# Quantisation of the feed-forward weight tiles, residual load and head-step stack of a fused attention block: three pieces of the schedule moved

## The chip, the cores and the metric

One core of a Trainium2 chip runs the kernel. The metric is the device time of one execution in microseconds (us), as the median of several runs. Engines are named as the profile names them: PE (matmuls and transposes), DVE (VectorE), ACT (ScalarE), POOL (GpSimd) and SP (SyncE, which issues DMAs here). SPq and ACTq are DMA issues of SP and of ACT.

## The reference

The input x is 4 batches of 512 tokens with 512 features, in float32. The block computes

```python
x = x + attention(layernorm(x), w_qkv, w_out, q_gamma, k_gamma)   # 16 heads of 32, causal, rotary
x = x + quant_dequant(layernorm(x)) @ quant_dequant(w_ffn).T
# quant_dequant: blocks of 128 elements, s = max|x| / 448, float8_e4m3(x / s) * s
```

Queries and keys are normalised per head (mean of squares, times gamma) before the rotary embedding.

## The kernel before, in words

Each batch's attention is worked in four **steps** of four heads, so there are 16 steps, s = 4b + hg for batch b and head group hg. Every float32 product is made of three matmuls on a high and a low part ("hi", "lo"). A step has these pieces, and each engine's program is written out by hand so that pieces of neighbouring steps interleave:

- `project` (L479 to L481, PE): queries, keys and values of step s + 2, in 16 chunks of three matmuls; ACT copies them out (`copy_qkv`, L943 and L944) and squares them (L948).
- Root mean squares and rotary parts for step s + 2: DVE sums the squares (L1251), POOL multiplies by cosine (L1691) and sine (`sin_part`, L338, four pieces), takes the power -1/2 (L1682) and multiplies (L1699), and DVE adds the two rotary parts (`rotated`, L1258).
- `transpose_qk` (L494, PE) for step s + 1; ACT copies the high part (`qk_hi`, L960), DVE makes the low part (`qk_lo`, L1265), and 24 DMAs of 64 KB put both into the **stack** of that step (`stack_rows`, L345). SP issues them, 8 queries hi, 8 keys hi, 4 queries lo, 4 keys lo. For steps 0 and 1 SP issues twelve and ACT twelve.
- `scores` (L509, PE) in 11 units, into two banks in turn; DVE takes the maximum of each unit (`row_max`, L1276), and a unit waits for the maximum of two units before. Unit 0 also waits for the stack.
- The 16 x 128 maxima are transposed (L516), negated by ACT and sent by a small DMA as the shift row (`shift_row`, L1035 and L1037). Then `t_scores` (L528, L533) makes transposed scores in 10 units, ACT takes the exponential (L968), and `attend` (L553) sums values (pv) and denominators (dn). DVE normalises (`normalise`, L1286 to L1295) in the step after, and ACT and POOL split the result (L972, L1713).

The output projection of a batch (`out_proj`) stands in the first two steps of the next batch, its feed-forward part in the third and fourth. The feed-forward weight has four 128-row tiles. A tile goes through `wffn_scale` (five DVE operations, L1303 to L1312: maximum, scale, its reciprocal, quotient, exponent bits), `wffn_round` (four, L1314 and L1365 to L1369), four transposes on PE (`transpose_wffn`, L597), the high part on ACT (`wffn_split_hi`, L988) and the low part on DVE (`wffn_split`, L1376). Tiles 0 to 2 are staged in the buffer `x1`, tile 3 in `q8`; `x1` later takes the residual input of a batch, so its first load waits for the transposes of tile 2. `y` and `mag` are work buffers for one tile at a time.

`first_steps` writes out steps 0 to 2 on each engine, and `body` the rest. What sets the order of the weight's work in `body` is a table from step to tile (here with DVE's lines, which stand behind `normalise(s - 1)`), and one number for the PSUM bank of the transposes:

```python
WFFN_AT = {3: 2, 4: 3}
WFFN_BANK = 3
...
if s in WFFN_AT:
    wffn_split(WFFN_AT[s])
...
if s == FIRST_STEPS:
    wffn_scale(3)
    wffn_round(3)
```

## Time and profile before

| | us |
|---|---|
| median of 3 runs (lowest, highest) | 525.68 (524.58, 526.55) |
| the profiled execution, its own time | 527.18 |
| its span (first to last instruction) | 525.4 |
| PE busy (share of the span) | 466.0 (89%) |
| DVE busy | 393.6 (75%) |
| POOL busy | 277.9 (53%) |
| ACT busy | 223.7 (43%) |
| mean granted TensorE clock | 0.977 of full |

The profile is of one execution. Busy shares are means over stages with different limits, so what counts is which wait ends last in a stage. All times below are microseconds from the start of the span, and steps 0 to 5 lie at about 48, 64, 97, 117, 144 and 176.

### The profile page before, as it was taken

What the parts mean: (1) busy time and instruction counts of PE and PEld (TensorE: products, weight loads), DVE (VectorE), ACT (ScalarE), POOL (GpSimd) and SP (SyncE); (2) the same over time, 40 slices, a digit from 0 to 9 for tenths busy, and PEclk for the clock granted to TensorE, in tenths of its full rate; (3) what the DMA queues carried; (4) which work ended last, traced back from release to release, by engine and by line L of the source; (5) the groups of instructions that cost most, each with busy time, mean ns of one, the idle gap of its engine ahead of it and who ended that gap; (6) DMA issues with size and microseconds to landing.
All of it is one profiled execution on the core that took longest, in us unless ns stands there. A gap on an engine that the chain in (4) does not pass through costs nothing.

```text
span 525.4 us, 8992 instructions
## 1 busy us (share of the span) xinstructions
PE 466.0 (89%) x3210; PEld 344.8 (66%) x3210; DVE 393.6 (75%) x1029; ACT 223.7 (43%) x477; POOL 277.9 (53%) x197
## 2 busy tenths in 40 slices
PE   0997698998989999898998999898999988899966
PEld 0996475848575877667585877666686854458744
DVE  4899879756787676879876766888765688775882
ACT  2642075462725426352524436343533336254540
POOL 5177714691725555392927473593927258230372
PEclk9999689998999999999999999999999999899998
DMA  8706204341453040312373130403342040602002
GB/s 241 250 17 156 70 2 101 112 103 39 97 187 91 11 102 10 87 36 71 113 230 71 29 94 1 101 22 86 117 142 62 7 100 15 162 22 102 1 0 80
DMA packets 31900, 43.88 MB, mean 84 GB/s; under 512 B 7408, under 2 KB 12400, under 8 KB 31856
## 3 DMA queue, kind: packets, MB, share of 16 engines
q1 hardware_dynamic: 26960, 37.94, 26.9%
q10 hardware_dynamic: 4896, 5.38, 3.7%
q8 instruction: 25, 0.41, 0.3%
q14 instruction: 19, 0.16, 0.1%
HBM read 13.80 MB, written 4.19 MB: 34 GB/s over the span
## 4 chain that ended last, share of the span: by engine, by line
PE 57%; DVE 19%; issue 5%; ACT 5%; POOL 4%; ACTq 3%; SPq 3%; DMA 3%; POOLq 0%; DVEq 0%
PE gp L479 6%; PE sp L509 5%; DVE sp L1276 5%; PE gp L480 5%; PE gp L481 5%; PE pv L553 5%; PE tp L533 5%; PE dn L553 4%; ACTq L345 3%; SPq L345 3%; PE tp L528 3%; PE tp L494 2%; PE sp L427 2%; PE sp L429 2%; DVE qkT_lo L1265 2%
## 5 line engine op out<-in xcount | busy, mean ns | idle before, releaser
L1276 DVE CUSTOM_DVE_ANT_0 sp<-sp,mask_q 128x128 f32<-128x128 f32 (+3 forms) x256 | 121.3, 511 | 48.0 <-PE sp L509 46.4
L968 ACT ACTIVATE prob<-tp 128x512 f32<-128x512 f32 x150 | 83.2, 600 | 73.8 <-PE tp L533 71.2
L509 PE MATMUL sp<-k_stack,q_stack 96*128 96x128 f32 (+3 forms) x256 | 77.7, 361 | 18.0 <-DVE rowmax L1276 15.5
L479 PE MATMUL gp<-wqkv_hi,hT_hi 128*128 128x384 f32 x248 | 89.4, 361 | 1.6 <-DVE hT_lo L1244 1.4
L1682 POOL TENSOR_TENSOR ss<-ss,half_neg 128x32 f32<-128x32 f32 (+1 forms) x17 | 87.3, 5134 | 2.0 <-DVE ss L1519 1.7
L480 PE MATMUL gp<-wqkv_lo,hT_hi 128*128 128x384 f32 x248 | 85.3, 344 | 0.0
L481 PE MATMUL gp<-wqkv_hi,hT_lo 128*128 128x384 f32 x248 | 84.8, 342 | 0.0
L1691 POOL TENSOR_TENSOR rot<-qk,rope_c 128x512 f32<-128x512 f32 x30 | 39.0, 1324 | 70.5 <-ACT qk L943 66.6
L533 PE MATMUL tp<-q_stack,k_stack 97*128 97x384 f32 (+2 forms) x240 | 68.4, 363 | 0.0
L509 PEld LDWEIGHTS sp<-k_stack,q_stack 96*128 96x128 f32 x256 | 45.3, 197 | 34.2 <-DVE rowmax L1276 29.9
L943 ACT COPY qk<-gp 128x256 f32<-128x256 f32 x62 | 23.3, 376 | 88.2 <-PE gp L481 86.2
L479 PEld LDWEIGHTS gp<-wqkv_hi,hT_hi 128*128 128x128 f32 x248 | 48.2, 195 | 10.8 <-issue 8.7
L480 PEld LDWEIGHTS gp<-wqkv_lo,hT_hi 128*128 128x128 f32 x248 | 48.3, 195 | 2.4
L481 PEld LDWEIGHTS gp<-wqkv_hi,hT_lo 128*128 128x128 f32 x248 | 47.8, 193 | 0.0
L528 PE MATMUL tp<-ident_bf,mask_q 128*128 128x256 bf16 (+1 forms) x150 | 39.4, 262 | 6.8 <-ACT prob L968 5.9
L338 POOL TENSOR_TENSOR tmp<-qk,rope_s 128x256 f32<-128x256 f32 x56 | 39.6, 747 | 9.1 <-DVE ss L1251 9.1
L553 PE MATMUL pv<-prob,v 128*32 128x512 f32 (+3 forms) x480 | 42.1, 447 | 1.2 <-DVE att L1295 1.2
L553 PE MATMUL dn<-prob,ones 128*32 128x512 f32 (+3 forms) x480 | 41.7, 443 | 0.0
L533 PEld LDWEIGHTS tp<-q_stack,k_stack 97*128 97x128 f32 x240 | 40.4, 198 | 0.1
L528 PEld LDWEIGHTS tp<-ident_bf,mask_q 128*128 128x128 bf16 x150 | 14.5, 97 | 36.4 <-ACT prob L968 21.6
L1276 DVE DVE_READ_ACCUMULATOR2_ANT rowmax<- 128x1 f32 x256 | 36.0, 141 | 0.0
L1699 POOL TENSOR_TENSOR rot<-rot,ss 128x1024 f32<-128x1024 f32 x15 | 28.8, 1923 | 5.7 <-DVE rot L1258 3.9
(243 smaller groups left out, 852.1 us busy)
## 6 DMA issues: line engine op xcount, KB each, us to landing
q_stack<-qkT_hi SPq DMA_DIRECT2D x128, 64.0 KB, 2.0
k_stack<-qkT_hi SPq DMA_DIRECT2D x104, 64.0 KB, 2.0
q_stack<-qkT_lo SPq DMA_DIRECT2D x64, 64.0 KB, 2.0
x<-in_L_attn_x SPq DMA_DIRECT2D x4, 1024.0 KB, 5.5
out<-x SPq DMA_DIRECT2D x16, 256.0 KB, 2.2
k_stack<-qkT_lo SPq DMA_DIRECT2D x52, 64.0 KB, 2.0
xh<-in_L_attn_x ACTq DMA_DIRECT2D x2, 1024.0 KB, 5.4
k_stack<-qkT_hi ACTq DMA_DIRECT2D x24, 64.0 KB, 2.1
```

The lines of the kernel that those rows point to most:

```text
L338: eng.tensor_tensor(t4[:, :, i, :, h * HALF:(h + 1) * HALF], src, sin, ALU.mult).then_inc(s_sin, 1)
L479: pe.matmul(dst, a_hi[:, i, :], w_hi[:, i], start=(i == 0), stop=False)
L480: pe.matmul(dst, a_hi[:, i, :], w_lo[:, i], start=False, stop=False)
L481: mm = pe.matmul(dst, a_lo[:, i, :], w_hi[:, i], start=False, stop=(i == G - 1))
L509: mm = pe.matmul(bank[:, lo:lo + width], q_st[:, j, t * P:(t + 1) * P], k_st[:, j, 0:width], start=(i == 0), stop=True, skip_group_check=True)
L528: pe.matmul(bank[:].rearrange("p (a n) -> p a n", n=P)[:, 0:(n - 1) * step + 1:step, :], mask_q[:, N - P:N], ident_bf[:].unsqueeze(1).to_b ...
L533: mm = pe.matmul(bank[:, lo:lo + width], k_st[:, j, kt * P:(kt + 1) * P], q_st[:, j, kt * P:N], start=False, stop=True, skip_group_check=True)
L553: mm = pe.matmul(dst[c, kt * P:N], lhs, prob[:, u, lo:lo + N - kt * P], start=(kt == 0), stop=(last_chunk and n == len(by_kt) - 1), skip_g ...
L968: act.activation(prob[:, v, :], tp[v % 2][:], ACT.Exp, scale=SM_SCALE).then_inc(s_exp, 1)
L1276: ins = dve.tensor_tensor_reduce(out=src, in0=src, in1=mask_q[:, N - w:N], scale=1.0, scalar=NEG, op0=ALU.add, op1=ALU.max, accum_out=m[:, ...
L1682: pool.tensor_tensor(dst, src, half_neg[:].to_broadcast([P, src.shape[-1]]), ALU.pow).then_inc(done, 1)
L1691: pool.tensor_tensor(r[:, :, i], raw[:, :, i], cos, ALU.mult).then_inc(s_cos, 1)
```

## The change

- The DVE work on tiles 1 to 3 moves back. Tile 1's scale leaves the place ahead of step 0's maxima and its round leaves the middle of step 1's maxima; both now stand after step 1's maxima, where tile 2's scale and round stood. Tile 2's scale goes to the end of step 2, its round to the end of step 3, and its transposes and split to step 4. Tile 3's scale and round go from step 3 to step 4, its transposes and split to step 5, in bank 0 instead of 3. PE's waits for the low parts (`s_wffn_lo`) are renumbered to fit.
- The first load of the residual input into `x1` is issued by ACT in step 4, behind the copy of tile 2, and no longer by SP behind the stack of step 4.
- Of the 24 DMAs of step 3's stack ACT issues eight (keys: four hi, four lo), SP sixteen.

```diff
@@ -55,8 +55,9 @@
 OUT_AT = {(0, 4): (0, 1), (1, 0): (2,), (1, 1): (3,)}
 OUT_AT_LAST = {(0, 4): (0, 1, 2, 3)}
 H_AT = ((), (), (0, 1), (2, 3), ())
-WFFN_AT = {3: 2, 4: 3}
-WFFN_BANK = 3
+WFFN_AT = {4: 2, 5: 3}
+WFFN_BANK = (3, 3, 3, 0)
+WFFN_DONE = {3: 2, 5: 3, 6: 4}
 FIRST_STEPS = 3
 
 Q8_AT = (0, 2)
@@ -389,7 +390,8 @@
             stack(2, 2)
             q.wait_ge(s_hT, TT * 2)
             q.dma_start(xh[:], w_out.rearrange("(g p) n -> p g n", p=P)).then_inc(s_wout_ld, 16)
-            stack(3, 3)
+            stack_rows(q, 3, 3, ((0, 0), (1, 0), (2, 1)), qkT_hi, s_qk_hi)
+            stack_rows(q, 3, 3, ((2, 0),), qkT_lo, s_qk_lo)
 
             def body(b, first, last):
                 for hg in range(FIRST_STEPS if first else 0, G):
@@ -399,17 +401,13 @@
                         stack_rows(q, s + 1, 3, ((2, 0),), qkT_lo, s_qk_lo)
                     elif not (last and hg == 3):
                         stack(s + 1, (hg + 1) % G)
-                    if first and hg == 3:
-                        q.wait_ge(s_wq_T, 3)
-                    if hg == 3:
-                        if not first:
-                            store(b - 1, range(2) if last else range(TT))
+                    if hg == 3 and not first:
+                        store(b - 1, range(2) if last else range(TT))
                         if last:
                             for w in range(2):
                                 q.wait_ge(s_fin, w + 1)
                                 q.dma_start(out_t[b - 1, LATE[w]], x1[:, LATE[w], :]).then_inc(s_out, 16)
-                        if not first:
-                            q.wait_ge(s_out, 16 * TT * b)
+                        q.wait_ge(s_out, 16 * TT * b)
                         q.dma_start(x1[:], x_t[bass.ds(b, 1)].rearrange("o p t d -> p (o t) d")).then_inc(s_x1l, 16)
 
             batches(q, body)
@@ -437,8 +435,8 @@
             def step_start(b, hg, first, last):
 
                 s = 4 * b + hg
-                if s - 1 in WFFN_AT or s == FIRST_STEPS:
-                    pe.wait_ge(s_wffn_lo, s - 1)
+                if s in WFFN_DONE:
+                    pe.wait_ge(s_wffn_lo, WFFN_DONE[s])
                 banks_free(s - 1)
                 if hg == 0:
                     pe.wait_ge(s_acc, summed(G * TT * (b - 1)))
@@ -461,6 +459,8 @@
                     if t == 3:
                         pe.wait_ge(s_wffn_lo, 1)
                 else:
+                    if b == 2 and t == 0:
+                        pe.wait_ge(s_wffn_lo, G)
                     pe.wait_ge(s_x1, TT * (b - 2) + t + 1)
                 for g in range(G):
                     mm = pe.transpose(slot[t][:, g * P:(g + 1) * P], xh[:, t, g * P:(g + 1) * P], ident[:])
@@ -594,7 +594,7 @@
             def transpose_wffn(t):
                 pe.wait_ge(s_wq, (QC + 1) * (t + 1))
                 for g in range(G):
-                    mm = pe.transpose(slot[WFFN_BANK][:, g * P:(g + 1) * P], wffn_stage[t][:, g * P:(g + 1) * P], ident[:])
+                    mm = pe.transpose(slot[WFFN_BANK[t]][:, g * P:(g + 1) * P], wffn_stage[t][:, g * P:(g + 1) * P], ident[:])
                 mm.then_inc(s_wq_T, 1)
 
             def slot_work(b, hg, k, first, last):
@@ -986,7 +986,7 @@
             def wffn_split_hi(t):
                 act.wait_ge(s_wq_T, t + 1)
                 act.copy(wffn_hi[:, :, t * P:(t + 1) * P],
-                         slot[WFFN_BANK][:].rearrange("p (g n) -> p g n", g=G)).then_inc(s_wffn_hi, 1)
+                         slot[WFFN_BANK[t]][:].rearrange("p (g n) -> p g n", g=G)).then_inc(s_wffn_hi, 1)
 
             def q8_copy(p, t):
                 n = TT * p + t
@@ -999,6 +999,8 @@
                         h_hi(b + 1, t)
                 if k == 0 and 4 * b + hg in WFFN_AT:
                     wffn_split_hi(WFFN_AT[4 * b + hg])
+                    if WFFN_AT[4 * b + hg] == 2:
+                        act.dma_start(x1[:], x_t[0]).then_inc(s_x1l, 16)
                 half = hg - ffn_from(last)
                 if half in (0, 1) and not first and k in Q8_AT:
                     q8_copy(b - 1, 2 * half + Q8_AT.index(k))
@@ -1129,9 +1131,11 @@
                 att_hi(0, 0)
                 copy_qkv(4, 0, 2)
                 qk_hi(3)
+                stack_rows(act, 3, 3, ((0, 1),), qkT_hi, s_qk_hi)
                 copy_qkv(4, 0, 3)
                 square(4)
                 shift_row(2, 2)
+                stack_rows(act, 3, 3, ((1, 1),), qkT_lo, s_qk_lo)
                 for v_ in range(0, 6):
                     exp(2, v_)
                 att_hi(1, 1)
@@ -1373,7 +1377,7 @@
             def wffn_split(t):
                 dve.wait_ge(s_wffn_hi, t + 1)
                 cols = slice(t * P, (t + 1) * P)
-                dve.tensor_tensor(wffn_lo[:, :, cols], slot[WFFN_BANK][:].rearrange("p (g n) -> p g n", g=G),
+                dve.tensor_tensor(wffn_lo[:, :, cols], slot[WFFN_BANK[t]][:].rearrange("p (g n) -> p g n", g=G),
                                   f(wffn_hi[:, :, cols]), ALU.subtract).then_inc(s_wffn_lo, 1)
 
             def first_steps():
@@ -1385,7 +1389,6 @@
                 wffn_scale(0)
                 rotated(1)
                 wffn_round(0)
-                wffn_scale(1)
                 row_max(0, 0, 0)
                 qk_lo(1)
                 row_max(0, 0, 1)
@@ -1394,15 +1397,12 @@
                     row_max(0, 0, u)
                 rotated(2)
                 ln_shift(1)
-                for u in range(0, 2):
+                for u in range(NS):
                     row_max(1, 1, u)
-                wffn_round(1)
-                for u in range(2, 11):
-                    row_max(1, 1, u)
-                wffn_scale(2)
+                wffn_scale(1)
                 qk_lo(2)
                 wffn_split(0)
-                wffn_round(2)
+                wffn_round(1)
                 h_lo(1, range(0, 1))
                 square_sums(3)
                 h_lo(1, range(1, 2))
@@ -1414,6 +1414,7 @@
                     row_max(2, 2, u)
                 qk_lo(3)
                 square_sums(4)
+                wffn_scale(2)
                 for k in range(4):
                     normalise(1, k)
                 rotated(4)
@@ -1450,9 +1451,10 @@
                         wffn_split(WFFN_AT[s])
                     if hg == 0 and not last:
                         ln_shift(b + 1)
-                    if s == FIRST_STEPS:
+                    if s == 4:
                         wffn_scale(3)
-                        wffn_round(3)
+                    if s in (3, 4):
+                        wffn_round(s - 1)
                     if first and hg == 3:
                         for g in range(G):
                             dve.wait_ge(s_wout_hi, g + 1)
```

The first place is DVE at the end of step 3, from the last operation of `normalise` to the first maximum of step 4. Before:

```order
L1295 TENSOR_TENSOR att<-pv,att 128x512
L1376 TENSOR_TENSOR wffn_lo<-sp,wffn_hi 128x4x128
L1303 TENSOR_REDUCE amax<-q 128x4
L1305 TENSOR_SCALAR scl<-amax 128x4
L1307 RECIPROCAL rscl<-scl 128x4
L1309 TENSOR_TENSOR y<-q,rscl 128x512
L1312 TENSOR_SCALAR mag<-y 128x512
L1314 TENSOR_SCALAR mag<-mag 128x512
L1365 TENSOR_TENSOR y<-y,mag 128x512
L1367 TENSOR_TENSOR y<-y,mag 128x512
```

Now:

```order
L1299 TENSOR_TENSOR att<-pv,att 128x512
L1318 TENSOR_SCALAR mag<-mag 128x512
L1369 TENSOR_TENSOR y<-y,mag 128x512
L1371 TENSOR_TENSOR y<-y,mag 128x512
L1373 TENSOR_TENSOR x<-y,scl 128x512
L1461 TENSOR_TENSOR wout_lo<-xh,wout_hi 128x512 x4
L1262 TENSOR_TENSOR rot<-rot,tmp 128x1024
L1280 ISA sp,rowmax<-sp,mask_q 128x128
```

The low part of tile 2 and the five operations of tile 3's scale are gone from here; four operations of a round remain, now of tile 2.

The second place is DVE at the end of step 4, from the split to the residual sums of the first batch (`out_sum`, x<-gp,x). Before:

```order
L1376 TENSOR_TENSOR wffn_lo<-sp,wffn_hi 128x4x128
L1238 SCALAR_TENSOR_TENSOR ln_nm<-ln_mv,ln_rs 128x4
L1258 TENSOR_TENSOR rot<-rot,tmp 128x1024
L1350 TENSOR_TENSOR x<-gp,x 128x512
L1354 BN_STATS f_st<-x 128x6
```

Now:

```order
L1242 SCALAR_TENSOR_TENSOR ln_nm<-ln_mv,ln_rs 128x4
L1307 TENSOR_REDUCE amax<-q 128x4
L1309 TENSOR_SCALAR scl<-amax 128x4
L1311 RECIPROCAL rscl<-scl 128x4
L1313 TENSOR_TENSOR y<-q,rscl 128x512
L1316 TENSOR_SCALAR mag<-y 128x512
L1318 TENSOR_SCALAR mag<-mag 128x512
L1369 TENSOR_TENSOR y<-y,mag 128x512
L1371 TENSOR_TENSOR y<-y,mag 128x512
L1373 TENSOR_TENSOR q<-y,scl 128x512
L1262 TENSOR_TENSOR rot<-rot,tmp 128x1024
L1354 TENSOR_TENSOR x<-gp,x 128x512
```

Tile 3's nine operations stand ahead of `rotated` and the two sums.

The third place is ACT in step 4, ahead of its first exponentials, as it is now:

```order
L948 ACTIVATE tmp<-qk 128x1024
L988 CAST wffn_hi<-sp 128x4x128
L1003 DMA x<-in_L_attn_x 128x4x512
L968 ACTIVATE prob<-tp 128x512 x4
L972 CAST attT_hi<-att 128x512
```

The load of the residual input is new there; the other rows stood in this order before.

## Rows read from the trace of the kernel before

**Rows 1.** Windows: busy us (instructions) of PE, PEld, DVE, ACT, POOL; PEclk, DMA share, GB/s.

```profile
49.40:63.50 14.10, 8.52 (x27) 5.47 (x25) 12.50 (x43) 0.00 (x0) 8.59 (x7) 0.73 0.46 110
63.50:97.00 33.50, 31.54 (x215) 23.51 (x216) 27.60 (x62) 21.69 (x44) 14.77 (x9) 0.91 0.25 63
...
120.60:124.00 3.40, 3.40 (x14) 3.40 (x14) 2.26 (x13) 0.00 (x0) 0.00 (x0) 0.51 0.00 0
...
149.50:176.00 26.50, 25.59 (x176) 18.59 (x176) 20.00 (x49) 11.04 (x25) 14.43 (x11) 1.00 0.34 93
```

**Rows 2.** Timeline, step 0: start, duration, engine, line, operation [idle before, releaser].

```profile
49.48 0.69 DVE L1303 TENSOR_REDUCE amax<-x 128x4 f32<-128x512 f32 x1
51.93 0.29 DVE L1276 CUSTOM_DVE_ANT_0 sp<-sp,mask_q 128x128 f32<-128x128 f32 x1
53.09 0.39 PE L509 MATMUL sp<-k_stack,q_stack 96*128 96x256 f32 x1 [1.78 <-DVE rowmax L1276]
```

**Rows 3.** Timeline of DVE, step 1, behind tile 1's round.

```profile
70.99 0.43 DVE L1276 CUSTOM_DVE_ANT_0 sp<-sp,mask_q 128x256 f32<-128x256 f32 x1 [1.22 <-PE sp L509]
```

**Rows 4.** Timeline, stacks of step 0 (two queues) and 3 (SP alone).

```profile
37.18 5.05 SPq L345 DMA_DIRECT2D q_stack<-qkT_hi  x8
37.19 5.38 ACTq L345 DMA_DIRECT2D k_stack<-qkT_hi  x8
...
101.83 6.01 SPq L345 DMA_DIRECT2D q_stack<-qkT_hi  x8
115.59 3.13 SPq L345 DMA_DIRECT2D k_stack<-qkT_lo  x4
117.20 0.34 PE L479 MATMUL gp<-wqkv_hi,hT_hi 128*128 128x384 f32 x1
120.15 0.33 PE L509 MATMUL sp<-k_stack,q_stack 96*128 96x128 f32 x1 [2.27 <-DMA k_stack<-qkT_lo]
```

**Rows 5.** Timeline of PE, steps 3 and 5: first score and first transpose of queries.

```profile
124.82 0.27 PE L494 MATMUL tp<-ident,rot 128*128 128x128 f32 x1
...
176.67 0.34 PE L509 MATMUL sp<-k_stack,q_stack 96*128 96x128 f32 x2
179.93 0.27 PE L494 MATMUL tp<-ident,rot 128*128 128x128 f32 x1
```

**Rows 6.** Timeline of ACT, first exponential of step 2.

```profile
110.61 0.60 ACT L968 ACTIVATE prob<-tp 128x512 f32<-128x512 f32 x1 [2.91 <-PE tp L533]
```

**Rows 7.** Timeline, end of step 3 and start of step 4.

```profile
139.23 0.68 DVE L1376 TENSOR_TENSOR wffn_lo<-sp,wffn_hi 128x512 fp32r<-128x512 f32 x1
142.14 0.43 DVE L1314 TENSOR_SCALAR mag<-mag 128x512 f32<-128x512 f32 x1
148.33 0.29 DVE L1276 CUSTOM_DVE_ANT_0 sp<-sp,mask_q 128x128 f32<-128x128 f32 x1
149.48 0.39 PE L509 MATMUL sp<-k_stack,q_stack 96*128 96x256 f32 x1 [2.62 <-DVE rowmax L1276]
```

**Rows 8.** Timeline, one DVE operation beside POOL's multiply, one beside its power.

```profile
44.28 2.02 POOL L1699 TENSOR_TENSOR rot<-rot,ss 128x1024 f32<-128x1024 f32 x1 [0.45 <-DVE rot L1258]
44.57 2.28 DVE L1365 TENSOR_TENSOR y<-y,mag 128x512 f32<-128x512 f32 x1
...
143.33 0.69 DVE L1367 TENSOR_TENSOR y<-y,mag 128x512 f32<-128x512 f32 x1
```

**Rows 9.** Timeline, step 4 and the start of step 5.

```profile
162.28 0.66 PE L597 MATMUL sp<-ident,q 128*128 128x128 f32 x4
168.44 2.82 POOL L338 TENSOR_TENSOR tmp<-qk,rope_s 128x256 f32<-128x256 f32 x4
171.29 1.24 DVE L1258 TENSOR_TENSOR rot<-rot,tmp 128x1024 f32<-128x1024 f32 x1 [4.15 <-POOL tmp L338]
176.03 0.44 PE L479 MATMUL gp<-wqkv_hi,hT_hi 128*128 128x384 f32 x1
```

**Rows 10.** Page, DMA issues: operation, count, KB each, median us to landing.

```profile
x<-in_L_attn_x SPq DMA_DIRECT2D x4, 1024.0 KB, 5.5
```

## The prediction
> **What bounds the kernel now.** I read the busy time by windows first [rows 1]. From step 4 on PE is close to full: 25.59 of 26.50 us in the stretch from 149.50 to 176.00. Time saved on DVE there comes back only where PE waits for it. Before that PE has holes. From 49.40 to 63.50 it is busy for 8.52 of 14.10 us while DVE is busy for 12.50, so DVE bounds step 0's maxima. Then I looked in the timelines for PE's waits of over 2 us up to step 5, and for what ended them. There are two: 2.27 us for a DMA of step 3's stack [rows 4] and 2.62 us for DVE's first maximum of step 4 [rows 7]. The change works on these three places. TensorE's granted clock is part of the bound: it reads 0.73 of full over step 0's maxima, 0.91 over steps 0 and 1 behind them and 0.51 from 120.60 to 124.00 [rows 1]. Full is 2.4 GHz and the other level 1.2, so the last stretch is at the lower one; PE had stood still for 2.27 us ahead of it.
>
> **Term 1, step 0.** Tile 1's scale runs from 49.48 to 51.93, when the first maximum starts [rows 2]. The scores that it reads were there, since PE next waits 1.78 us for that maximum [rows 2]. Its removal moves DVE's chain, and what hangs on it, ahead by 51.93 - 49.48 = **2.45 us**. I leave the clock as it was: PE is as sparse as before in the DVE-bound stretch. What is late next is the same chain of maxima, so this gain isn't capped.
>
> **Step 1: nothing.** Tile 1's round also leaves the maxima of step 1. DVE then waited 1.22 us for PE's next scores [rows 3], so the round was covered and the wait only gets longer. Behind the maxima a scale and a round stood and still stand, of tile 1 now: the same nine operations, 0. Tile 1's transposes come late in step 2 and find it done.
>
> **Term 2, stack of step 3.** SP alone issues 24 DMAs, from 101.83 to 115.59 + 3.13 = 118.72 [rows 4], and the last lands at 120.15. In step 5, which has no such wait, the first score follows the first product by 176.67 - 176.03 = 0.64 us [rows 5, 9]; here by 120.15 - 117.20 = 2.95 [rows 4]. With 16 issues left on SP, at 5.05 / 8 = 0.63 us each [rows 4] plus about 1 us of the excess that 6.01 shows over 5.05, SP ends at 101.83 + 10.1 + 1.0 = 112.9. ACT's four hi issues end by 104.5 and its four lo ones, at 5.38 / 8 = 0.67 each [rows 4], end within a few tenths of 110.61, where ACT had stood idle for 2.91 us [rows 6]; that idle time is their cover, and were it gone they would cost 4 x 0.67 = 2.7. The stack is whole near 115, ahead of the 117.84 at which PE wants it. Gain 2.95 - 0.64 = **2.31 us**.
>
> On a rule that speaks against this edit: two queues at once took 5.05 and 5.38 us for eight DMAs each, against 5.05 to 6.01 for eight on one [rows 4], so issue was the limit and two queues double it. The Trainium skill, "DMA: Bandwidth & Descriptors", section "Issuing engines are not separate DMA queues", says that all engines' DMAs run on the same 16 DMA engines, and that a second issuer saves only sequencer time, usually small beside the transfer. By that rule the gains of terms 2 and 3 would be near zero; the row has the issue at 0.63 us for each 64 KB, which here is not small.
>
> **Term 3, clock.** From the first score to the first transpose of queries step 3 takes 124.82 - 120.15 = 4.67 us and step 5, at full clock, 179.93 - 176.67 = 3.26 [rows 4, 5]. Without the idle time ahead I expect no fall of the clock here: **1.41 us**.
>
> **Step 2: nothing.** Tile 2's scale, some 2.3 us, now stands ahead of a `normalise` that waited for PE. It delays the attention of step 1 by 0.6 us or so, more if POOL's sine pieces hold DVE up; the first user on PE has slack, and 0 is taken. Its cover is DVE's long idle time ahead of step 3.
>
> **Term 4, end of step 3.** The low part of tile 2 and tile 3's scale run from 139.23 to 142.14 and go; four operations of a round follow as before. The first maximum of step 4 comes at 148.33 - 2.91 = 145.42 [rows 7]. PE waited 2.62 us [rows 7] and reaches this place some 0.5 earlier still, as its four transposes go too, so PE takes it all: **2.91 us**. Next in line are the stack of step 4 (SP no longer sends the residual load behind it) and PE itself, both within 0.3 us; this term is nearly at its cap.
>
> **Term 5, step 4: a cost.** Two things come in. ACT issues the residual load ahead of its exponentials, which PE waits for: about 0.4. DVE gets tile 3's nine operations, the scale at 2.91 [rows 7] less 0.6 for the split, 2.3, and the round at 0.43 + 3 x 0.72 = 2.6 [rows 7, 8]. They go where DVE waits for POOL, 4.15 us from 171.29 - 4.15 = 167.14 on [rows 9], so undisturbed they end at 172.1; `rotated` at 1.2 and two sums and one statistic at 0.7 each (0.69 is the price of such an operation [rows 8]) end at 175.4, before PE's 176.03 [rows 9]. PE needs the second sum to start step 5. Undisturbed the cost is ACT's 0.3 to 0.4.
>
> But POOL works in that stretch: four sine pieces in 168.44 + 2.82 [rows 9]. Beside POOL's multiply a DVE operation of 0.69 took 2.28 and ended 0.55 us after POOL's had [rows 8]. A piece is 2.82 / 4 = 0.71 us, and I let four of DVE's operations meet one each, at 0.5: +2.0. The second sum ends at 177.4 and PE starts step 5 late by 177.4 - 176.03 = **1.4 us**. The ends are 0.3 (nothing meets) and, at 2.28 - 0.69 = 1.59 for each of six operations, 9.5 - 0.6 = 8.9. I take a value near the lower end because the pieces are a third of the multiply's length. The residual load lands 5.5 us [rows 10] behind its issue at 163.5 (transposes' end at 162.94 and a cast of 0.6), so by 169 to 171, ahead of the first sum near 175.
>
> **Term 6, step 5.** Four transposes of tile 3 come in on PE where no wait covers them. In step 4 they took from 162.28 to 162.83: **0.5 us**, at most the row's 0.66 [rows 9].
>
> **Sum.** -2.45 - 2.31 - 1.41 - 2.91 + 1.4 + 0.5 = -7.2 us. The profiled execution took 527.18, so 520.0; the median of the runs is 1.50 lower, so **518.5**. A measurement of this kernel tells some 0.5%, 2.6 us, from no change.
>
> **Rivals.**
>
> A. *The clock holds in step 0.* With 2.45 us less of waiting PE may be busy enough to keep 2.4 GHz. For it: the clock fell only behind this stretch, and PE's share there rises. Against it: after 51.3 PE still has to wait for every maximum. DVE's waits for slow scores there, some 1.5 us, would go, and PE's dense work behind, half as fast over about (1 - 0.91) x 2 x 33.5 = 6 us [rows 1], would shrink by some 2: 518.5 - 3.5 = 515.0.
>
> B. *Transfers bound the stack,* so two queues don't help. Two queues in step 0 speak against it. Terms 2 and 3 go: 522.2.
>
> C. *Step 0's gain is given back* to PE or POOL before step 2. For it: PE is nearly full from 63.50 to 97.00, and the maxima of step 1 wait for it. Against: PE's work there starts from the last maxima of step 0. 518.5 + 2.45 = 521.0.
>
> D. *POOL's power holds DVE too.* Then DVE's last operations of step 4 wait for its end near 176.6 and PE starts step 5 some 6 us late: 518.5 - 1.4 + 6 = 523.1. The 0.69 of an operation in the middle of the power speaks against it [rows 8]. The Trainium skill, "SBUF — State Buffer", section "Who interferes with whom", has this case as a rule: a DVE instruction with two SBUF inputs and a POOL instruction that reads SBUF exclude each other, whoever starts first holding the ports for the whole instruction. By that rule the trace agrees for the multiply, and not for the power.
>
> E. *Slower: step 4's cover fails.* Six of tile 3's operations each wait as long as the worst row, 1.59 us; the sums end 9.5 later, at 184.9, and PE stands still for 8.9 us at the start of step 5. That is longer than the 2.27 us behind which the clock fell before, so two stretches at the low clock follow at 1.41 each. -9.08 + 0.5 + 8.9 + 2.8 = +3.1: 528.8. It decides once idle time and clock together pass 8.6 us. Against it: sine pieces are short and end at 171.3.
>
> F. *The change does not do what it says:* a renumbered wait holds PE where the old one did. 525.7.
>
> **How the numbers follow.** Forecast (516.5 to 520.5) 0.52, A 0.18, B 0.09, C 0.11, D 0.04, E 0.03, F 0.03. Faster by over 0.5% (below 523.05) are the forecast, A, B and C: 0.90. Within 0.5% are D and F: 0.07. Slower is E: 0.03. The range 513.5 to 522.5 reaches from A, with 1.5 for how long the clock stays low, to B, and leaves out D, E and F and the tails.
>
> **What would show it.** Step 0: the first maximum directly behind tile 0's round, near 49.5. Step 3: the first score within 0.7 of the first product, no wait for k_stack, the clock at 1.00 behind it. Step 4: the first maximum some 9 us earlier than 148.33, PE's wait under 0.3. Step 4's end: DVE no longer waits 4 us ahead of `rotated`, tile 3's operations read 1.0 to 1.5 us instead of 0.7, PE's gap ahead of step 5 is 1 to 2 us. Wrong would be a gap of over 4 us there, a stack wait in step 3 of over 1 us, or a first maximum of step 1 that is not 2 us earlier.

## The result and the profile after

| | before | after |
|---|---|---|
| median of 20 executions, us (lowest, highest) | 527.09 (524.58, 530.42) | 521.94 (517.71, 525.87) |
| ratio, 95% interval | | 0.9895 (0.987 to 0.9919) |
| the profiled execution, its own time | 527.18 | 523.99 |
| its span | 525.4 | 522.2 |
| PE busy | 466.0 | 469.8 |
| mean granted TensorE clock | 0.977 | 0.967 |

The change makes the kernel 5.2 us faster by the medians, 5.5 by the ratio. The ratio leaves out the one execution of 525.87, more than 1.5% above the fastest. The forecast was 7.2 faster. PE is busy for 3.8 us longer though it does the same matmuls, and its mean clock is lower: that is the first hint of where the rest went.

The windows, over the stretches that answer to those of before [rows 1] (the columns are the same): step 0's maxima, step 1 up to the transpose of its maxima, 34 us behind step 0's maxima, and the start of step 3.

```profile
47.20:58.90 11.70, 8.18 (x27) 5.42 (x25) 10.34 (x38) 0.00 (x0) 8.63 (x7) 0.74 0.56 133
58.90:79.90 21.00, 20.77 (x86) 15.88 (x87) 10.69 (x38) 10.50 (x20) 3.60 (x2) 0.58 0.03 7
61.00:95.00 34.00, 32.64 (x196) 24.69 (x197) 22.52 (x49) 19.65 (x39) 10.90 (x8) 0.77 0.20 48
118.00:121.50 3.50, 3.50 (x23) 3.18 (x22) 2.63 (x16) 0.95 (x4) 2.46 (x2) 1.00 0.00 0
```

Step 0's maxima are short now, and as sparse on PE as before (0.74 against 0.73). Then PE is full for 21 us at a clock of 0.58. The same piece of step 1 in the trace of before had 0.82:

```profile
63.56:80.02 16.46, 15.92 (x85) 11.55 (x86) 13.44 (x42) 10.30 (x20) 3.60 (x2) 0.82 0.04 9
```

At the start of step 3 the clock reads 1.00, not 0.51.

The timeline at the start of step 0 (last operation of tile 0's round, first maximum, PE's first wait), for [rows 2]:

```profile
45.41 1.83 DVE L1373 TENSOR_TENSOR x<-y,scl 128x512 f32<-128x512 f32 x1
47.27 0.30 DVE L1280 CUSTOM_DVE_ANT_0 sp<-sp,mask_q 128x128 f32<-128x128 f32 x1
50.35 0.44 PE L509 MATMUL sp<-k_stack,q_stack 96*128 96x384 f32 x1 [1.00 <-DVE rowmax L1280]
```

The first maximum stands directly behind the round, and PE's first wait for a maximum is 1.00 us instead of 1.78. Step 0's first score came 2.2 us earlier in this execution (46.14 against 48.34) for no reason of the change: the work ahead of it is the same. So I compare lengths of stretches, not times of day.

The stack of step 3 in the timelines of SPq, ACTq, ACT and PE, for [rows 4, 6]:

```profile
101.70 6.30 SPq L346 DMA_DIRECT2D q_stack<-qkT_hi  x8
108.05 2.51 SPq L346 DMA_DIRECT2D k_stack<-qkT_hi  x4
110.60 2.51 SPq L346 DMA_DIRECT2D q_stack<-qkT_lo  x4
101.71 3.47 ACTq L346 DMA_DIRECT2D k_stack<-qkT_hi  x4
108.17 2.73 ACTq L346 DMA_DIRECT2D k_stack<-qkT_lo  x4
111.66 0.23 PE L528 MATMUL tp<-ident_bf,mask_q 128*128 128x128 bf16 x1 [0.85 <-ACT prob L968]
117.59 0.34 PE L479 MATMUL gp<-wqkv_hi,hT_hi 128*128 128x384 f32 x1
118.13 0.56 PE L509 MATMUL sp<-k_stack,q_stack 96*128 96x128 f32 x4
```

SP ends its issues at 113.11 (112.9 was predicted), and the first score follows the first product by 0.54 us with no wait. The wait for ACT's exponential in step 2's transposed scores is 0.85 us, where before it was 0.33: ACT issues until 110.90 and its first exponential starts at 111.00, 0.4 us later than before.

The end of step 3 and the start of step 4, DVE and PE, for [rows 7]:

```profile
135.83 0.71 DVE L1318 TENSOR_SCALAR mag<-mag 128x512 f32<-128x512 f32 x1
142.30 0.29 DVE L1280 CUSTOM_DVE_ANT_0 sp<-sp,mask_q 128x128 f32<-128x128 f32 x1
143.45 0.50 PE L509 MATMUL sp<-k_stack,q_stack 96*128 96x256 f32 x2 [0.61 <-DVE rowmax L1280]
```

The end of step 4, DVE, POOL and PE, for [rows 9]:

```profile
161.02 0.68 DVE L1307 TENSOR_REDUCE amax<-q 128x4 f32<-128x512 f32 x1
165.48 1.11 DVE L1369 TENSOR_TENSOR y<-y,mag 128x512 f32<-128x512 f32 x1
166.62 0.69 DVE L1371 TENSOR_TENSOR y<-y,mag 128x512 f32<-128x512 f32 x1
167.34 0.69 DVE L1373 TENSOR_TENSOR q<-y,scl 128x512 f32<-128x512 f32 x1
162.40 3.64 POOL L339 TENSOR_TENSOR tmp<-qk,rope_s 128x256 f32<-128x256 f32 x4
166.00 5.86 POOL L1684 TENSOR_TENSOR ss<-ss,half_neg 128x32 f32<-128x32 f32 x1
171.36 0.41 PE L479 MATMUL gp<-wqkv_hi,hT_hi 128*128 128x384 f32 x1 [1.28 <-DVE x L1354]
```

Tile 3's nine operations take 161.02 to 168.03. DVE is now what PE waits for ahead of step 5, for 1.28 us.

The whole program up to step 6 as lengths of stretches, in us. The marks are the first score of a step (S) and the transpose of its maxima (M), both from PE's timeline, and each row is one trace. The last seven rows are experiments; e9 is the changed kernel once more, and e2, e3 and e7 have its code up to M1. e1, which is told below, has the code of before up to M1 (15.21 and 16.12).

| | S0 to M0 | M0 to M1 | M1 to S2 | S2 to S3 | S3 to M3 | M3 to M4 | M4 to S5 | S5 to S6 |
|---|---|---|---|---|---|---|---|---|
| before | 15.22 | 16.46 | 17.16 | 22.97 | 12.60 | 26.07 | 17.85 | 29.36 |
| after | 12.76 | 20.98 | 17.16 | 21.09 | 11.19 | 23.46 | 19.18 | 29.76 |
| e9 | 11.63 | 17.07 | 17.13 | 20.94 | 11.18 | 23.47 | 19.19 | 29.76 |
| e2 | 12.43 | 17.33 | 17.15 | 23.11 | 11.30 | 23.43 | 19.19 | 29.76 |
| e3 | 11.64 | 21.00 | 17.15 | 22.26 | 11.19 | 25.49 | 17.86 | 29.75 |
| e7 | 12.37 | 16.11 | 17.14 | 22.37 | 11.20 | 23.47 | 17.86 | 30.64 |
| e4 | 11.33 | 14.54 | 17.14 | 21.03 | 11.20 | 23.47 | 19.21 | 29.76 |
| e6 | 13.80 | 15.45 | 17.15 | 22.98 | 14.05 | 27.44 | 17.87 | 29.37 |
| e11 | 11.36 | 14.54 | 17.12 | 20.90 | 11.19 | 23.46 | 17.88 | 29.75 |

In this pair of profiles the change won 2.46 us in step 0 and lost 4.52 in step 1; it won 1.88 + 1.41 around the stack, 2.61 at the end of step 3, and paid 1.33 and 0.40 in steps 4 and 5. A further 1.2 us went between steps 8 and 9, where the clock fell behind a wait of 0.91 us; the same 1.1 to 1.4 us are lost there in the traces of e4 and e11, and in none of the eleven others, that of before and e9 among them, so nothing ties them to the change.

### The profile page after: what moved, and what is told of

Same layout as the page of the kernel before. It is cut to its first block, busy times and chain, and to the rows that moved or that the text cites. A ratio compares the mean times of both kernels' runs of the same rounds, so it can differ in the third digit from the quotient of the medians.

```text
span 522.2 us, 8990 instructions
## 1 busy us (share of the span) xinstructions
PE 469.8 (90%) x3210; PEld 347.8 (67%) x3210; DVE 397.9 (76%) x1029; ACT 223.7 (43%) x477; POOL 279.7 (54%) x197
## 3 DMA queue, kind: packets, MB, share of 16 engines
HBM read 13.80 MB, written 4.19 MB: 34 GB/s over the span
## 4 chain that ended last, share of the span: by engine, by line
PE 59%; DVE 24%; issue 5%; POOL 4%; ACT 4%; ACTq 2%; DMA 2%; SPq 0%; POOLq 0%; DVEq 0%
PE sp L509 6%; PE tp L533 6%; DVE sp L1280 6%; PE pv L553 5%; PE gp L479 5%; PE dn L553 5%; PE gp L480 5%; PE gp L481 5%; PE tp L528 3%; ACTq L346 2%; PE tp L494 2%; DVE qkT_lo L1269 2%; PE sp L425 2%; ACT prob L968 2%; PE sp L427 2%
## 5 line engine op out<-in xcount | busy, mean ns | idle before, releaser
L509 PE MATMUL sp<-k_stack,q_stack 96*128 96x128 f32 (+3 forms) x256 | 78.9, 366 | 11.5 <-DVE rowmax L1280 11.3
L533 PE MATMUL tp<-q_stack,k_stack 97*128 97x384 f32 (+2 forms) x240 | 71.2, 377 | 0.0
L528 PE MATMUL tp<-ident_bf,mask_q 128*128 128x256 bf16 (+1 forms) x150 | 40.8, 272 | 6.4 <-ACT prob L968 6.3
L533 PEld LDWEIGHTS tp<-q_stack,k_stack 97*128 97x128 f32 x240 | 42.7, 209 | 0.1
L1255 DVE TENSOR_REDUCE ss<-tmp 128x32 f32<-128x1024 f32 x15 | 18.3, 1217 | 17.6 <-ACT tmp L948 17.6
```

The costliest lines, as they stand in the source:

```text
L509: mm = pe.matmul(bank[:, lo:lo + width], q_st[:, j, t * P:(t + 1) * P], k_st[:, j, 0:width], start=(i == 0), stop=True, skip_group_check=True)
L528: pe.matmul(bank[:].rearrange("p (a n) -> p a n", n=P)[:, 0:(n - 1) * step + 1:step, :], mask_q[:, N - P:N], ident_bf[:].unsqueeze(1).to_b ...
L533: mm = pe.matmul(bank[:, lo:lo + width], k_st[:, j, kt * P:(kt + 1) * P], q_st[:, j, kt * P:N], start=False, stop=True, skip_group_check=True)
```

## Experiments

The theory that the traces suggest, called P below: step 0's gain is paid back in step 1 by PE at the lower clock, which PE's idle time in step 0's maxima brings. Its rivals: term 1 came whole and the long low stretch of the one profile was chance (N); or the gain is lost in step 1 to POOL or ACT whatever the clock does.

Medians are of 5 to 12 executions. Each group of experiments ran on a chip of its own, beside its own executions of the kernel before (median 527.97 with e1 to e4, 528.45 with e5 to e8, 528.73 with e9 to e12), so the ratios are the better comparison across groups. Each label has one trace.

### Does step 1 pay back step 0 by the clock? (e4, e6)

The edit of `e4_fill` in the changed kernel; `e6_before_fill` has the same in the kernel before, with six more ahead of the third score. The added matmuls compute nothing that is used. There are 16 of them in e4 and 22 in e6, where the expectations speak of 18 and 24.

```diff
+            def fill(n):
+                for i in range(n):
+                    pe.matmul(dn[:, 0:3 * P], hT_hi[:, 0, 0, :], wqkv_hi[:, 0, 0:3 * P], start=True, stop=True)
...
-                for u in range(2, 4):
-                    scores(0, 0, u)
+                scores(0, 0, 2)
+                fill(4)
+                scores(0, 0, 3)
                 project(3, 3, 1, [2])
-                for u in range(4, 6):
-                    scores(0, 0, u)
+                fill(4)
+                scores(0, 0, 4)
+                fill(1)
+                scores(0, 0, 5)
                 project(3, 3, 1, [3])
                 for u in range(6, 11):
                     scores(0, 0, u)
+                    fill(1)
+                fill(2)
                 transpose_max(0, 0)
```

> The changed kernel with 18 idle matmuls of 384 columns (results unused, into the bank of the denominators) between the scores of step 0, where PE waits for DVE's maxima. They are worth nothing but PE activity. Theory P: the clock stays at or returns to full sooner, PE's dense work of step 1 runs at full clock, and the time falls below the changed kernel's by 3 to 6 us: 516 to 519. Rival (the clock falls and returns for a reason that does not hang on PE's idle time in this stretch): nothing gained, or up to 1.5 us lost where the added matmuls delay a score: 522 to 523.5.

> The kernel before with 24 idle matmuls of 384 columns between the scores of step 0. If PE's activity there is what sets the clock, it gains as e4_fill did over the changed kernel, 3 us or more: the low stretch of about 13 us (56 to 69) goes, worth at most 6.5 us at full load, less the share in which PE waited anyway: 527.5 - 3.5 = 524.0. Then the whole change is worth 524.0 - 518.7 = 5.3 with the clock held, or 7.2 less term 3 as predicted. If the clock does not follow the filling, 527.5.

Measured: e4 518.66 us, ratio 0.9839 (0.9794 to 0.9884); e6 526.41, ratio 0.9971 (0.9948 to 0.9994), a gain of 1.5 to 2 us where 3.5 was expected. Windows of e4, step 0's maxima and step 1 up to the transpose of its maxima:

```profile
47.20:59.00 11.80, 11.42 (x53) 9.43 (x51) 11.20 (x38) 0.77 (x1) 8.29 (x8) 0.88 0.55 135
59.00:73.60 14.60, 13.64 (x87) 9.63 (x87) 10.41 (x38) 10.19 (x20) 5.06 (x2) 1.00 0.04 10
```

With PE kept busy in the maxima the same 86 or so matmuls of step 1 run at 1.00 instead of 0.58 and take 14.54 us instead of 20.98. So it is PE's idle time in step 0's maxima that brings the low clock of step 1, and that part of theory P is shown. What it is worth in the whole time is less sure: e4 is 3.3 us below the changed kernel by the medians and 3.0 by the ratios, but only 1.1 by the ratio of e9, the changed kernel once more (0.9859), whose interval overlaps e4's. All five filled versions of the changed kernel, e4, e8 and e10 to e12, have 14.53 to 14.56 there.

The window of e6 over step 1 tells something more:

```profile
60.87:76.32 15.45, 13.81 (x86) 9.58 (x86) 14.29 (x42) 10.19 (x20) 5.51 (x2) 1.00 0.04 9
```

At full clock step 1's maxima take 15.45 us with tile 1's round among them and 14.54 without: DVE is busy for 14.29 of 15.45. At the low clock of the profile of before DVE had waited for PE [rows 3], and the round looked covered. With the clock held in both kernels the two steps up to M1 take 29.25 and 25.87 us, 3.38 less, where I had 2.45 + 0. The two ratios give the whole change with the clock held in steps 0 and 1: 0.9839 / 0.9971 = 0.987, or 7.0 us less, with about 0.5% (2.7 us) on either side. That doesn't tell it from the 5.5 us of the change as it stands.

### Is the long low stretch of the one profile chance? (e9)

> The changed kernel once more, as it is, beside the next three on the same chip. Four traces of this code up to step 1 (the changed kernel, e2_stack_sp, e3_tile3_early, e7_round3_in_maxima) show the low clock of steps 0 and 1 ending at 76, 68, 76 and 65 us, with step 1's maxima done 33.7, 29.8, 32.6 and 28.5 us after the first score. Theory P says that this spread, not the edits, is what the medians of these kernels scatter by: 521.9 again within 1, its executions from 518 to 525 us, the mean granted clock between 0.961 and 0.984 and the time falling as it rises. Rival: on one chip its executions agree within 1 us.

Measured: 520.78 us, ratio 0.9859 (0.9822 to 0.9896), from 519.4 to 524.75; the mean clock from 0.967 to 0.980. Windows of step 1 from M0 to M1, of e9 and of e2, whose code is the same up to there:

```profile
57.97:75.04 17.07, 16.61 (x85) 12.04 (x85) 10.43 (x38) 10.40 (x20) 4.72 (x2) 0.77 0.04 9
```

```profile
60.08:77.41 17.33, 16.89 (x86) 12.28 (x87) 10.43 (x38) 10.40 (x20) 3.95 (x2) 0.76 0.04 9
```

Five traces of one code have M0 to M1 at 20.98, 17.33, 21.00, 16.11 and 17.07: the low stretch comes in all five, its end at 65 to 76 us is chance. So rival N is right that the length of the stretch in the one profile was chance, and the stretch itself is not: all five traces have one. In the 20 executions of the changed kernel the 14 with a mean clock up to 0.970 have a median of 523.1 us, the six above it 519.5. What is paid back differs from one execution to the next. The other half of theory P, that this makes the kernel's own median stable within 1 us, fell just short: 520.8 against 521.9.

Step 1 is not the only stretch that scatters. In the traces of e1, e5 and e9 the clock fell again from some 437 us on for about 10 us, against 3 to 7 us in the others, and the piece from step 13's maxima to step 14's took 31.90 to 32.04 us, against 29.53 to 30.00 in the eleven others. The mean clock of an execution doesn't tell the two places apart. The profile of before is also a lucky one: in 51 other executions of that kernel the mean clock lies from 0.961 to 0.977, and only 8 of them reach its 0.977, while the changed kernel's 0.967 is near the middle of its 20. So the pair of profiles makes the payback look larger than it is in most executions. By its ratio e9 is 7.4 us faster than the kernel before, and its interval holds both that and 5.5: how far the gain fell short of 7.2 is itself uncertain.

### Undoing tile 1's move (e1, e5)

```diff
                 wffn_round(0)
+                wffn_scale(1)
                 row_max(0, 0, 0)
...
-                for u in range(NS):
+                for u in range(0, 2):
                     row_max(1, 1, u)
-                wffn_scale(1)
+                wffn_round(1)
+                for u in range(2, 11):
+                    row_max(1, 1, u)
...
-                wffn_round(1)
```

> The changed kernel, but tile 1's scale stands ahead of step 0's maxima again and its round in the middle of step 1's; nothing of the weight stands behind step 1's maxima. Theory P (payback by the clock): in the changed kernel's profile the 2.45 us won in step 0 were lost again in step 1, where PE stayed at the lower clock (0.50) until about 76 us instead of 69. Then this kernel is no slower than the changed one: 521 to 522.5 us, with the first score of step 2 at the same distance from the first projection as in the changed kernel, within 1 us, and the clock back near 69 to 70. Rival N (term 1 is real, and the low stretch in that one profile was chance): 521.9 + 2.45 = 524.4, with the low clock ending as late as in the changed kernel in some executions and not in others. Granted clock of the execution under P above that of the changed kernel (0.967), about 0.975.

> e4_fill with tile 1's scale ahead of step 0's maxima and its round in step 1's maxima again (as in e1_tile1_back), and six more idle matmuls ahead of the third score, where PE then waits longest. The clock should stay at full here as in e4_fill. Theory P (term 1 was sized right, and only the clock took it back): with the clock out of the way tile 1's scale costs its full 2.45 us, so 518.7 + 2.4 = 521.1, and the first score of step 2 comes 2.4 us later than in e4_fill, counted from the first score of step 0. Rival C' (step 1 gives the gain back whatever the clock does, to POOL or ACT): 518.7 and no later score.

Measured: e1 522.0 us, ratio 0.9898 (0.9862 to 0.9934); e5 520.56, ratio 0.9868 (0.9829 to 0.9907), 1.9 above e4. Both expectations had left out that, with tile 1 gone from behind step 1's maxima, where before tile 2 had stood, M1 to S2 is 15.53 and 15.52 us instead of 17.15, 1.6 less. S0 to M0 is 15.21 in e1, 2.45 more than in the changed kernel, as term 1 had it; M0 to M1 is 16.12. So e1 by itself does not tell the theories apart. Up to M1 it is a second trace of the code of before, though, and agrees with the first: 31.33 us from S0 to M1 against 31.68, at a clock of 0.84 against 0.82 in step 1:

```profile
61.99:78.11 16.12, 15.56 (x86) 11.28 (x86) 13.17 (x40) 10.29 (x20) 3.60 (x2) 0.84 0.04 10
```

e5 points to term 1's size: 3.4 less 1.6 is 1.8, and 1.9 came. But its trace has a fall of the clock in step 1 (S0 to M1 30.15, against 25.87 in e4), so the agreement is worth little, and the pair e4 and e6 carries the argument.

### The stack from one queue again (e2, e10)

`e2_stack_sp` in the changed kernel, `e10_fill_stack_sp` the same in e4:

```diff
-            stack_rows(q, 3, 3, ((0, 0), (1, 0), (2, 1)), qkT_hi, s_qk_hi)
-            stack_rows(q, 3, 3, ((2, 0),), qkT_lo, s_qk_lo)
+            stack(3, 3)
...
-                stack_rows(act, 3, 3, ((0, 1),), qkT_hi, s_qk_hi)
...
-                stack_rows(act, 3, 3, ((1, 1),), qkT_lo, s_qk_lo)
```

> The changed kernel with all 24 DMAs of step 3's stack issued by SP again. By terms 2 and 3: PE waits some 2.3 us for the last of them, the clock falls behind that wait, and the time is 521.9 + 2.3 + 1.4 = 525.6; ACT no longer has 2.5 to 3.5 us of issues ahead of its first exponential of step 2, which may give back up to 0.4, so 525.2. Rival B (the transfers bound the stack): 522. Rival (only the wait counts, the clock does not fall): 524.2.

> e4_fill (clock held through steps 0 and 1) with all 24 DMAs of step 3's stack issued by SP again: terms 2 and 3 without the scatter of step 1. The trace of e2_stack_sp had the 2 us wait ahead of step 3 but no fall of the clock behind it. If term 3 comes in only some executions: 518.7 + 2.0 = 520.7, with executions of two kinds about 1.5 us apart. If the clock falls behind that wait each time, as term 3 has it: 518.7 + 3.4 = 522.1.

Measured: e2 524.06 us, ratio 0.9934 (0.9906 to 0.9963); e10 520.16, ratio 0.9845 (0.981 to 0.988). By the medians that is 2.1 and 1.5 us; e10's ratio cannot be told from e4's. The traces can: S2 to S3 is 23.11 in e2 and 23.27 in e10, against 21.03 in e4. e10 at the start of step 3, the timeline of PE and the window behind it:

```profile
114.83 0.66 PE L508 MATMUL sp<-k_stack,q_stack 96*128 96x128 f32 x4 [2.57 <-DMA k_stack<-qkT_lo]
```

```profile
114.83:118.33 3.50, 3.50 (x22) 3.19 (x23) 2.63 (x16) 0.47 (x2) 0.13 (x1) 1.00 0.00 0
```

PE waited for 2.57 us and the clock stayed at 1.00. So term 2 is real, at 2.0 to 2.2 us, and term 3 came in some executions alone: the wait is in the traces of before, e6, e2 and e10, the fall behind it in the first two.

### Tile 3's place (e3, e7, e8, e11)

`e3_tile3_early` puts tile 2's round into step 2 and tile 3's scale and round into step 3. `e7_round3_in_maxima` puts the four operations of tile 3's round among step 5's maxima, `e8_fill_round3` does so in e4, and `e11_fill_round3_late` puts them behind the last maximum of step 5, in e4.

```diff
e3:
                 rotated(4)
+                wffn_round(2)
                 wffn_split(1)
...
-                    if s == 4:
+                    if s == 3:
                         wffn_scale(3)
-                    if s in (3, 4):
-                        wffn_round(s - 1)
+                        wffn_round(3)
e7, e8 (loop of row_max):
+                        if s == 5 and 1 <= u <= 4:
+                            wffn_round(3, (u - 1,))
e11 (behind the loop of row_max):
+                    if s == 5:
+                        wffn_round(3)
e7, e8, e11:
-                    if s in (3, 4):
-                        wffn_round(s - 1)
+                    if s == 3:
+                        wffn_round(2)
```

> The changed kernel with tile 2's round at the end of step 2 and tile 3's scale and round at the end of step 3 as before; transposes and splits as in the changed kernel. It takes back term 5 but for ACT's issue and most of term 4. At the end of step 3 DVE then has 2.3 us more than the changed kernel, at the start of step 5 PE has no wait: 521.9 + 2.3 - 1.3 = 522.9. If POOL had made the changed kernel's gap in step 5 much larger than 1.3 in most executions (theory E in part), this kernel is faster than the changed one: below 521. If tile 2's round has no cover at the end of step 2 (rival), another 2 to 3 us: 525.5.

> The changed kernel with the four operations of tile 3's round taken from the end of step 4 and put one each behind the second to fifth maximum of step 5, where DVE waits for PE. It tests term 5: PE's gap of 1.28 us ahead of step 5 ends with DVE's second residual sum, behind nine operations of tile 3. With four of them (0.84 + 1.11 + 0.69 + 0.69 = 3.3 us) gone the gap closes wholly: 521.9 - 1.3 = 520.6. If the gap is set by POOL's sine pieces and not by DVE's work, it stays: 521.9.

> e4_fill and e7_round3_in_maxima together, the best version so far if both mechanisms hold and are independent: 518.7 - 1.3 = 517.4. If they are not, 518.7.

> e4_fill with tile 3's whole round behind the last maximum of step 5, where DVE waits 2.8 us for ACT's squares. In e8_fill_round3 PE's gap ahead of step 5 was gone (1.3 us won), but step 5's maxima took 0.9 us longer with the round's operations among them. Here both should be had: 518.7 - 1.3 = 517.4, and against e8_fill_round3 the step from the fifth to the sixth 0.9 us shorter. Rival: the round ends too late for tile 3's transposes and PE waits for it in step 5: as e4_fill.

Measured: e3 523.54 us, ratio 0.9932 (0.9903 to 0.9961); e7 521.72, 0.9883 (0.9836 to 0.993); e8 517.13, 0.9805 (0.9767 to 0.9843); e11 516.04, 0.9758 (0.9728 to 0.9788).

In e3 M3 to M4 is 2.03 us longer than in the changed kernel (term 4, less the split) and M4 to S5 is 1.32 shorter (term 5): both sizes stand, within 0.3. S2 to S3 is 1.2 longer, though: PE waits 1.11 us for DVE's low part of tile 1 ahead of step 3, so tile 2's round is only partly covered at the end of step 2. e7's S2 to S3 is longer too (22.37), but from a fall of the clock at 108 to 112 us that its edit, which starts in step 4, can't have made. By its median e7 can't be told from the changed kernel; the trace tells more. In e7 and e8 the gap ahead of step 5 is gone (17.86 against 19.18), but S5 to S6 is 30.64 to 30.66 instead of 29.76, so 0.9 of 1.3 goes back. PE in step 5 of e8 shows where 0.6 of it goes, a new wait for a maximum:

```profile
173.39 0.50 PE L509 MATMUL sp<-k_stack,q_stack 96*128 96x512 f32 x1 [0.61 <-DVE rowmax L1290]
```

In e11, timelines of PE ahead of step 5 and of DVE behind its maxima:

```profile
162.33 0.44 PE L479 MATMUL gp<-wqkv_hi,hT_hi 128*128 128x384 f32 x1
173.92 0.42 DVE L1328 TENSOR_SCALAR mag<-mag 128x512 f32<-128x512 f32 x1
175.83 1.79 DVE L1383 TENSOR_TENSOR q<-y,scl 128x512 f32<-128x512 f32 x1
```

No wait ahead of the first product, and the round fills the time in which DVE waited 2.8 us for ACT's squares, so 17.88 and 29.75 are had together. e11 is the best version here, 12.8 us faster than the kernel before by its ratio and some 5 faster than the changed one beside it (0.9758 against 0.9859).

### Filling the wait ahead of step 0 too (e12)

```diff
+                fill(10, sp_[0])
                 transpose_qk(1)
                 project(3, 3, 0, [0, 1], free=TT * 3 + 0 - 1)
```

> e11_fill_round3_late with ten more idle matmuls of 384 columns where PE waits 2.4 us for the rotated keys ahead of step 0's first scores. Behind that wait the clock fell for 3 to 5 us in the traces of e3_tile3_early, e4_fill and e5_fill_tile1_back and not in the others. If PE's idle time is what makes it fall, this removes it: nothing in the executions where it did not fall, 1 to 2 us in the others: 516.5. If the idle matmuls run past the end of the wait, they cost up to 0.5: 517.5.

Measured: 517.07 us, ratio 0.9776 (0.9735 to 0.9818), from 512.9 to 520.48: not to be told from e11. Whether the falls ahead of step 0 are gone stays open; its trace has none, nor has e11's.

## Why the prediction was right, and where not

The sign was right, the terms 2, 4, 5 and 6 were right in mechanism and size, and term 1 failed at the clock. The range 513.5 to 522.5 held by 0.6 us. That is in part luck: its upper end was set for rival B, which is refuted, and the 516.5 to 520.5 that had a chance of 0.52 missed. The time was 3.4 us above the forecast, and of that the unchanged kernel's own median makes 1.4 (525.68 in three executions, 527.09 in twenty); the gain was 5.2 to 5.5 us for 7.2.

**Term 1, 2.45.** Its size on DVE is right: S0 to M0 fell by 2.46 in this pair, to 12.43 and 12.37 in e2 and e7, and by 2.45 with the idle matmuls (13.80 in e6, 11.35 in e8). It reads 11.63 in e9 and e3, where the clock had fallen just ahead and the first score came 0.5 us later behind the transposes. The step that failed is "I leave the clock as it was". PE left the maxima with the clock low, and the dense matmuls of step 1 that follow ran at half speed for 6 to 17 us more, by chance. In the pair of profiles this cost 4.52 us. Five traces of the new code have 28.48 to 33.74 us from S0 to M1, median 29.76 and mean 30.66, and the two of the old code 31.68 and 31.33; that leaves 1.7 of gain by the median and 0.8 by the mean. How much of 2.45 the average execution keeps can't be settled with so few. This is close to rival C's time (521.0), and half its mechanism: PE was full in step 1 (20.77 of 21.00 us) and took the gain, but full because of the clock, which C does not name; with the clock held neither PE nor POOL took it. Rival A was right that the clock there is worth some 3 us (e4: 3.3 by the medians, 1.1 to 3.0 by the ratios), and wrong that 2.45 us less of waiting would hold it.

**Step 1, nothing.** Off by 0.9 at full clock (15.45 against 14.54). The wait of 1.22 us [rows 3] was DVE's wait for a slow PE, so it was no cover of its own.

**Term 2, 2.31.** Measured 2.02 (e2) and 2.24 (e10). ACT's four hi issues were dearer than I had them, 3.47 for some 2.7 us, and delayed nothing that PE waits for; the four lo ones took 2.73, as predicted, and the 0.5 us by which PE's wait for the exponentials grew is their price. The 2.02 and 2.24 are net of it. Rival B is refuted by the same traces. The Trainium skill, "DMA: Bandwidth & Descriptors", section "Issuing engines are not separate DMA queues", has a second issuer save only sequencer time, usually small beside the transfer. The first half fits: here what was saved is issue time. The second doesn't for the 24 DMAs together: before, their issues took 16.9 us, and PE went on 1.4 us behind the last of them [rows 4].

**Term 3, 1.41.** Right in the pair of profiles (S3 to M3 fell by 1.41), and given as certain where it comes in some executions: in two of four traces with that wait.

**Term 4, 2.91.** Measured 2.61. The round's first operation took 0.71 us instead of 0.43 [rows 7], beside the end of POOL's sine pieces, which run from 133.45 for 2.81 us; that is the 0.3.

**Term 5, 1.4.** Measured 1.33. The nine operations took 7.0 us, I had 4.9 + 2.0. Eight of them read 0.68 to 1.11, though, not 1.0 to 1.5, and the reciprocal 0.18: five of them, not four, lose 0.28 to 0.56 us each against their reading in the trace of before. The operations beside POOL's power took 0.69 and 0.69, so rival D is out, and with a gap of 1.28 us for 8.9 E is too. The Trainium skill, "SBUF — State Buffer", section "Who interferes with whom", lets a two-input DVE instruction and a POOL instruction that reads SBUF exclude each other for the whole instruction. The 1.11 us at 165.48 beside the last sine piece agrees; the two of 0.69 us inside a power of 5.86 us do not. ACT's issue of the residual load, 0.4 in my sum, delayed nothing: PE waits 0.45 and 0.29 us in step 4's transposed scores and sums, against 0.42 and 0.28 before.

**Term 6, 0.5.** Measured 0.40.

With the clock held the terms 1, 2, 4, 5 and 6 as measured are 3.38 (S0 to M1) + 1.95 (S2 to S3, both of e6 against e4) + 2.61 - 1.33 - 0.40 = 6.2 us, and the ratios give 7.0; the rest is within their intervals, or e6's falls of the clock in steps 3 and 4. As the kernels stand, with 0.8 to 1.7 for term 1 and half of 1.41 for term 3, the same sum is an estimate of 4.3 to 5.2 us, where 5.2 to 5.5 was measured.

## What to carry to other kernels

In this kernel time won on the engine that holds PE back was worth its face value only where PE's clock was up in what followed: look at the granted clock of the dense stretch behind the edit, and price the edit at both levels. A wait that "covers" an operation must be asked which engine's speed makes it; a wait for a slow PE goes when the clock does not fall. Where a code's low stretch is a matter of chance, one profile of each version can show a loss of 4.5 us that the medians don't have, so compare stretch by stretch over several traces.

## What the runs showed of the hardware

- Idle matmuls in PE's short waits (0.2 to 1.1 us each in the trace of the changed kernel, up to 1.8 before) kept the granted clock at 1.00 through step 1 in the traces of e4, e6, e8, e10, e11 and e12; in e5's it fell to 0.50 around 70 us all the same. They were worth 3.3 us in the median of the changed kernel (1.1 to 3.0 by the ratios) and 2.0 us in that of the kernel before (1.5 by the ratio).
- A wait of PE of 2.3 to 2.6 us is followed by a fall to the lower clock in some executions and not in others of the same code. Ahead of step 3 it fell behind 2.27 us (before, e6) and not behind 2.43 (e2) and 2.57 (e10); ahead of step 4 behind 2.61 (e6) and not behind 2.62 (before) and 2.43 (e3). Ahead of step 0, where PE waits 2.34 to 2.37 us in thirteen traces, it fell in five (e3, e4, e5, e9, e10).
- The first score of step 0 came between 46.14 and 48.91 us after the start of the span, over thirteen traces with the same work ahead of it: that alone scatters the time by 2.8 us, more than the 0.5% (2.6 us) of the prediction.
